# A recommendation tower on one core: an eighth one-hot field less in the last block, block 0's layer 1 behind a Gram tile, two pair moves on another queue, and transposes behind later one-hot fields

## The chip, the cores and the metric

The kernel runs on 1 core of one Trainium2 chip. Times are device microseconds (us) of that core. Most executions of one kernel agree within 0.3%.

## The reference

For each of 2048 samples, 26 table rows (128 numbers each) are looked up and set beside the sample's dense row. All pairs of the 27 vectors are multiplied (a Gram matrix), the upper triangle is kept, the dense row is added, and three layers follow:

```python
e = jnp.stack([tbl_0[ids[:, 0]], ..., tbl_25[ids[:, 25]]], axis=1)
T = jnp.concatenate([dense[:, None, :], e], axis=1)
Z = jnp.einsum('bnd,bmd->bnm', T, T)
z = Z[:, iu0, iu1]                       # triu, k=1: 351 numbers
h = jnp.concatenate([z, r_dense], axis=1)
h = jnp.maximum(h @ W_top1 + b_top1, 0.0)   # 479 -> 512
h = jnp.maximum(h @ W_top2 + b_top2, 0.0)   # 512 -> 256
y = h @ W_top3                              # 256 -> 1
```

Ten of the tables have 1000 rows, seven 1250, eight 12500 and one 125000.

## The kernel before

The samples are worked in eight blocks of 256, each in two halves of 128. A field reaches the tile `fieldsT` (dimension on the partitions, fields and samples beside them) in one of two ways.

*Gathered fields.* GpSimd issues one indirect DMA per field and half (L359), into `rows`. TensorE turns four fields at a time with the identity (`transposes`, L381), into one of two PSUM tiles `turned`; ScalarE (L547) and VectorE (L737) copy them out by turns (`fields_out`): of the five groups of a first half, groups 0, 2 and 4 go to ScalarE, 1 and 3 to VectorE. The gather of the next block into the same place waits for the transposes.

*One-hot fields.* For nine of the tables of 1000 rows, which are kept in SBUF in a high and a low part, VectorE compares the sample's row number with all row numbers (`onehot_half`, L719 and L727), and TensorE multiplies the result with the table (`onehots`, L394): 16 matmuls of 256 columns per field, into one of two PSUM banks `layer`. ScalarE copies the bank out (`onehots_out`, L554). `ONEHOTS` gives the number of one-hot fields of each block; the rest are gathered.

*The Gram matrices.* A block has eight Gram tiles of 32 samples (`grams`, L408; 8 matmuls of 4 samples, 16 in the records, since each goes in two passes), four for each half, in two PSUM tiles by turns. ScalarE (L596) and VectorE (L782) copy each into `gram` (`gram_out`). When the four tiles of a half are out, nine DMAs (`move_pairs`, L265) move the triangle into `pairs`; `gram` may be written again by tile 4 when the first half's moves have landed. ScalarE rounds the pairs to a high part (`pairs_high`, L582), VectorE subtracts for the low part (`pairs_low`, L760), and layer 1 of the block (L427 to L429, 48 matmuls) runs one block later, its outputs copied at L605. Layers 2 and 3 (L461, L469) of block n-1 stand among the Gram tiles of block n.

Each engine works its own list in order; only semaphores tie them. TensorE's order from block 2 on is a loop over the one-hot fields k = 0 to 8 with transposes in it, layer 1 of the block before, then for the second half a transpose group and a Gram tile by turns, layer 2, Gram tile 4, layer 3, Gram tile 5, then what is done early for the next block, Gram tiles 6 and 7. Early are two one-hot fields (`EARLY_ONEHOTS`) and, with `EARLY` = 2, the first two transpose groups:

```python
for k in range(max(TG[n] - EARLY, ONEHOTS[n])):      # L486
    if EARLY_ONEHOTS[n] <= k < ONEHOTS[n]:
        onehots(n, k)
    if k + EARLY < TG[n]:
        transposes(n, 0, k + EARLY)
```

In block 0 the order is written out. Block 1 has four early one-hot fields (two of them set aside in `h2`), and a loop of one field and one transpose group for each of five groups. SyncE's queue holds the loads, all moves but those of the last block (which SyncE, GpSimd and ScalarE share), and the stores. `PARTS`, `MOVES` and `LAST_ACT` are lists of what is split or moved where.

## Time and profile before

| | |
|---|---|
| median of 3 runs | 399.98 us (399.6 to 400.79) |
| the profiled execution, its own time | 400.0 us |
| its span, first to last instruction | 398.2 us |
| TensorE (PE) busy | 367.1 us, 92% |
| GpSimd (POOL) busy | 278.2 us, 70% |
| VectorE (DVE) busy | 244.0 us, 61% |
| ScalarE (ACT) busy | 177.4 us, 45% |
| mean granted clock of TensorE | 0.983 |

The share of busy time is a mean over stages. A busy TensorE isn't one at its peak: matmuls are pipelined, so that a row's duration of one (289 ns) is more than the distance to the next. In the rows an engine's idle time stands in square brackets with what ended it; "issue" is time in which it waited for nothing that the profile shows. PE is TensorE's matmuls, PEld its weight loads, SPq and ACTq the DMA-issuing instructions of SyncE and ScalarE.

### The profile page before, as it was taken

How to read it: one execution, taken by the hardware profiler on the slowest of the kernel's cores; microseconds unless marked ns; L12 is line 12 of the kernel's file. 1: busy time of each engine (PE TensorE's matmuls, PEld its weight loads, DVE VectorE, ACT ScalarE, POOL GpSimd, SP SyncE). 2: the span in 40 equal slices, each digit the busy share in tenths (PEclk: the TensorE clock that was granted, in tenths of full speed). 3: DMA queues.
4: the chain of work that ended last, by engine and by line, in shares of the span. 5: the costliest groups of instructions: out<-in, count | busy, mean ns of one | idle time of the engine just before them, and what ended most of it. 6: DMA issues, size and time to landing. Idle time of an engine off the chain costs nothing.

```text
span 398.2 us, 7863 instructions
## 1 busy us (share of the span) xinstructions
PE 367.1 (92%) x2976; PEld 354.2 (89%) x2976; DVE 244.0 (61%) x502; ACT 177.4 (45%) x390; POOL 278.2 (70%) x287
## 2 busy tenths in 40 slices
PE   0867997979989999999999999999999999999976
PEld 0867996979889999999999999999999999999965
DVE  4999756667249681797349681797349681752420
ACT  3551534625264363544364363544364363544422
POOL 6787778777777777777777777777777777760320
PEclk9998998989999999999999999999999999999989
DMA  7976223342324423252224323262224323220110
GB/s 259 321 256 200 60 70 110 90 159 53 85 57 124 134 58 80 61 189 60 69 68 121 139 56 83 65 192 54 71 66 121 137 58 82 63 58 2 22 20 0
DMA packets 22530, 39.55 MB, mean 99 GB/s; under 512 B 6954, under 2 KB 14415, under 8 KB 22494
## 3 DMA queue, kind: packets, MB, share of 16 engines
q0 software_dynamic: 9184, 18.00, 17.1%
q1 hardware_dynamic: 13170, 21.00, 16.3%
q8 instruction: 24, 0.39, 0.4%
q14 instruction: 12, 0.10, 0.1%
q10 hardware_dynamic: 140, 0.07, 0.1%
HBM read 35.94 MB, written 0.01 MB: 90 GB/s over the span
## 4 chain that ended last, share of the span: by engine, by line
PE 71%; POOL 12%; issue 6%; ACT 5%; DMA 4%; SPq 1%; DVE 0%; ACTq 0%
PE layer L394 28%; PE gram_ps L408 22%; POOL rows L359 12%; PE layer L461 5%; PE turned L381 4%; PE layer L427 3%; PE layer L429 3%; PE layer L428 3%; DMA h<-in_tables 3%; ACT fieldsT L554 2%; ACT gram L596 1%; DMA pairs<-rows 1%; ACT fieldsT L547 1%; PE layer L469 1%; DMA rows<-in_table,gather_ids 1%
## 5 line engine op out<-in xcount | busy, mean ns | idle before, releaser
L359 POOL DMA_INDIRECT rows<-in_table,gather_ids x272 | 271.6, 999 | 84.1 <-issue 80.8
L394 PE MATMUL layer<-onehot,table_hi 128*128 128x256 f32 x576 | 143.0, 289 | 18.4 <-DVE table_lo L787 9.8
L394 PE MATMUL layer<-onehot,table_lo 128*128 128x256 f32 x576 | 140.2, 284 | 0.0
L394 PEld LDWEIGHTS layer<-onehot,table_hi 128*128 128x128 f32 x576 | 110.5, 192 | 21.2 <-issue 18.0
L408 PE MATMUL gram_ps<-fieldsT 128*122 128x104 f32 x1024 | 119.5, 271 | 3.3 <-ACT gram L596 2.0
L408 PEld LDWEIGHTS gram_ps<-fieldsT 128*122 128x122 f32 x1024 | 115.7, 189 | 7.0 <-issue 4.2
L394 PEld LDWEIGHTS layer<-onehot,table_lo 128*128 128x128 f32 x576 | 110.6, 192 | 0.0
L719 DVE TENSOR_SCALAR onehot<-ids_all,row_number 128x513 fp32r<-128x513 int32 (+1 forms) x168 | 97.4, 647 | 4.5 <-PE layer L394 1.8
L596 ACT ACTIVATE gram<-gram_ps 26x208 f32<-26x208 f32 x180 | 60.7, 337 | 69.0 <-PE gram_ps L408 37.7
L554 ACT ACTIVATE fieldsT<-layer 128x256 f32<-128x256 f32 x70 | 43.9, 634 | 66.0 <-PE layer L394 58.8
L727 DVE TENSOR_SCALAR onehot<-ids_all,row_number 128x512 fp32r<-128x512 int32 (+1 forms) x152 | 65.2, 483 | 8.3 <-DMA ids_all<-in_ids_t 3.1
L782 DVE COPY gram<-gram_ps 26x208 f32<-26x208 f32 x60 | 20.5, 358 | 75.7 <-PE gram_ps L408 42.3
L381 PE MATMUL turned<-ident,rows 128*128 128x128 f32 x272 | 42.0, 275 | 1.3 <-DMA rows<-in_table,gather_ids 1.1
L737 DVE COPY fieldsT<-turned 128x512 f32<-128x512 f32 (+1 forms) x40 | 25.9, 648 | 26.3 <-PE turned L381 25.3
L381 PEld LDWEIGHTS turned<-ident,rows 128*128 128x128 f32 x272 | 32.3, 144 | 2.4 <-DMA rows<-in_table,gather_ids 2.4
L461 PE MATMUL layer<-h,w_sb 128*128 128x256 f32 x128 | 28.9, 379 | 0.0
L547 ACT ACTIVATE fieldsT<-turned 128x512 f32<-128x512 f32 (+1 forms) x40 | 27.5, 686 | 2.4 <-PE turned L381 1.7
L427 PE MATMUL layer<-pairs_hi,w_hi 126*128 126x256 f32 (+1 forms) x84 | 24.3, 290 | 2.5 <-DVE pairs L760 2.5
L461 PEld LDWEIGHTS layer<-h,w_sb 128*128 128x128 f32 x128 | 23.7, 190 | 2.9
L605 ACT ACTIVATE h<-layer,b_sb 128x256 f32<-128x256 f32 x28 | 13.3, 475 | 29.0 <-PE layer L429 29.0
L429 PE MATMUL layer<-pairs_hi,w_lo 126*128 126x256 f32 (+1 forms) x84 | 24.2, 288 | 0.0
L428 PE MATMUL layer<-pairs,w_hi 126*128 126x256 f32 (+1 forms) x84 | 24.0, 286 | 0.0
(69 smaller groups left out, 210.4 us busy)
## 6 DMA issues: line engine op xcount, KB each, us to landing
ids_all<-in_ids_t SPq DMA_DIRECT2D x8, 778.5 KB
rows<-in_table,gather_ids POOLq DMA_INDIRECT x272, 2.7
ids_all<-in_ids_t SPq DMA_DIRECT2D x8, 519.0 KB, 4.2
gram<-in_tables SPq DMA_DIRECT2D x7, 512.0 KB, 5.6
h<-in_tables SPq DMA_DIRECT2D x2, 512.0 KB, 7.5
denseT<-in_dense SPq DMA_DIRECT2D x8, 128.0 KB, 2.4
h<-in_w SPq DMA_DIRECT2D x4, 256.0 KB, 3.0
pairs<-gram SPq DMA_DIRECT2D x15, 39.0 KB
```

Source lines behind the costliest of these rows:

```text
L359: eng.indirect_dma_start(rows[:, h, f, :], None, gather_tables[f], bass.IndirectOffsetOnAxis(ap=gather_ids[:, n * TB + h, f:f + 1], axis=0))\
L381: mm = eng.transpose(turned_ps[t % 2][:, at:at + P], rows[:, h, f, :], ident[:, :])
L394: mm = eng.matmul(bank(use)[:, 0:BS], part[:, f, half * HC + c, :], onehot[:, u % RING, half * HC + c, f % UNIT * BS:(f % UNIT + 1) * BS], ...
L408: mm = eng.matmul(gram_ps[m % 2][0:GM, g, 0:QUADS * NI], left, right, start=True, stop=True)
L427: eng.matmul(ps, w_hi, hi, start=(first and k == tiles[0]), stop=False)
L428: eng.matmul(ps, w_hi, lo, start=False, stop=False)
L429: mm = eng.matmul(ps, w_lo, hi, start=False, stop=(last and k == tiles[-1]))
L461: mm = eng.matmul(bank(use)[:, 0:BS], w2_sb[:, k, c * P:(c + 1) * P], h1[:, k, :], start=(k == 0), stop=(k == C1 - 1))
L554: eng.activation(fieldsT[:, :, :, NI - f].rearrange("p (h g) q -> p h q g", g=GR), layer_ps[k % 2][:, 0:BS].rearrange("p (h q g) -> p h q ...
L596: eng.activation(to, of, ACT.Copy).then_inc(gram_out_act, 1)
L719: mm = eng.tensor_scalar(onehot[:, u % RING, c, 0:ROWS_OF * row] .rearrange("p (r s) -> p r s", s=row), indices[:, :, 0:row], row_number[: ...
L727: eng.tensor_scalar(onehot[:, u % RING, c, 0:size], ids_all[:, j * PAIR:j * PAIR + size], row_number[:, c:c + 1], None, ALU.is_equal)
```

## The change

1. `ONEHOTS` of the last block is 8 in place of 9. Its ninth one-hot field is gathered there: 18 gathers a half, two fields in transpose group 4.
2. Block 0's first nine moves: the two largest (`FIRST_ACT`) are issued by ScalarE, behind its copies of Gram tile 3, and count on a semaphore of their own.
3. Layer 1 of block 0 and its copies stand behind Gram tile 0 of block 1. So the first transpose group of block 1's second half stands ahead of it too.
4. From block 2 on no transposes are early. The groups 0 to 4 of the first half stand behind the one-hot fields k = 0, 1, 3, 4, 5 (`GROUP_BEHIND`; fields 0 and 1 themselves are still early), where groups 2, 3, 4 stood behind k = 0, 1, 2.

```diff
-ONEHOTS = (9, 9, 9, 9, 9, 9, 9, 9)
+ONEHOTS = (9, 9, 9, 9, 9, 9, 9, 8)
...
-    EARLY, EARLY_AT, LAYER3_AT = 2, NG - 2, NH + 1
+    EARLY_AT, LAYER3_AT = NG - 2, NH + 1
+    GROUP_BEHIND = {0: 0, 1: 1, 3: 2, 4: 3, 5: 4}
+    PAIRS_HIGH_AT = 5
...
+        FIRST_ACT, FIRST_SP = MOVES[:2], MOVES[2:]
...
+        def first_moved(eng, n):
+            eng.wait_ge(pairs_moved[0], 16 * (len(MOVES) * (n + 1) - len(FIRST_ACT)))
+            if n == 0:
+                eng.wait_ge(pairs_moved_act, 16 * len(FIRST_ACT))
...
@block.sync
-                move_pairs(eng, n, 0, MOVES, pairs_moved[0])
+                move_pairs(eng, n, 0, MOVES if n else FIRST_SP, pairs_moved[0])
...
@block.tensor
-                    for k in range(max(TG[n] - EARLY, ONEHOTS[n])):
-                        if EARLY_ONEHOTS[n] <= k < ONEHOTS[n]:
+                    for k in range(ONEHOTS[n]):
+                        if k >= EARLY_ONEHOTS[n]:
                             onehots(n, k)
-                        if k + EARLY < TG[n]:
-                            transposes(n, 0, k + EARLY)
-                if n == 1:
-                    eng.wait_ge(weights_loaded, 16 * N_WEIGHTS)
-                    eng.wait_ge(lo_made, NU)
-                if n > 0:
+                        if k in GROUP_BEHIND:
+                            transposes(n, 0, GROUP_BEHIND[k])
+                if n > 1:
                     layer1(n - 1)
...
                         if m < NH:
                             grams(n, [m])
+                        if n == 1 and m == 0:
+                            eng.wait_ge(weights_loaded, 16 * N_WEIGHTS)
+                            eng.wait_ge(lo_made, NU)
+                            layer1(0)
                         if m < TG[n] - 1:
                             transposes(n, 1, 1 + m)
...
                 if 0 < n < NB - 1:
-                    for g in range(EARLY):
-                        transposes(n + 1, 0, g)
                     for f in range(EARLY_ONEHOTS[n + 1]):
                         onehots(n + 1, f)
...
@block.scalar
                     gram_out(0, 3)
+                    move_pairs(eng, 0, 0, FIRST_ACT, pairs_moved_act)
                     for g in range(2, TG[0]):
                         fields_out(0, 1, g)
...
```

ScalarE's and VectorE's lists take the same order for their copies, and those that waited for all nine first moves of block 0 wait by `first_moved`. Three places in the order of instructions follow (the line numbers of the changed kernel are higher by 7 to 13; `gram_ps` is a Gram tile in PSUM, `turned` a transposed group, `layer` a bank, `h` the activations).

ScalarE in block 0, from the copies of Gram tile 3 on, before:

```order
L596 ACTIVATE gram<-gram_ps 26x26x8 [waits gram_made]
L596 ACTIVATE gram<-gram_ps 26x26x8 x2
L547 ACTIVATE fieldsT<-turned 128x4x32x4 [waits turned]
L625 ACTIVATE w_hi<-h 128x512 [waits unit_loaded9]
L625 ACTIVATE w_hi<-h 128x512 [waits unit_loaded10]
```

and now:

```order
L609 ACTIVATE gram<-gram_ps 26x26x8 [waits gram_made]
L609 ACTIVATE gram<-gram_ps 26x26x8 x2
L270 DMA pairs<-gram 26x3x128 [waits gram_out_dve,gram_out_act]
L270 DMA pairs<-gram 23x3x128
L559 ACTIVATE fieldsT<-turned 128x4x32x4 [waits turned]
```

The two moves stand ahead of the copy of a transpose group and of two splits of w1.

ScalarE in block 1, from its last one-hot copies on, before (TensorE's own list mirrors it: what is copied here is made there in this order):

```order
L554 ACTIVATE fieldsT<-layer 128x2x4x32 [waits bank_made] x2
L547 ACTIVATE fieldsT<-turned 128x4x32 [waits turned]
L582 ACTIVATE pairs_hi<-pairs 126x512 [waits pairs_moved1,pairs_moved0]
L582 ACTIVATE pairs_hi<-pairs 124x256
L605 ACTIVATE h<-layer,b_sb 128x256 [waits bank_made,weights_loaded]
L605 ACTIVATE h<-layer,b_sb 128x256 [waits bank_made] x3
L596 ACTIVATE gram<-gram_ps 26x26x8 [waits pairs_moved1,gram_made]
```

and now:

```order
L566 ACTIVATE fieldsT<-layer 128x2x4x32 [waits bank_made] x2
L559 ACTIVATE fieldsT<-turned 128x4x32 [waits turned]
L595 ACTIVATE pairs_hi<-pairs 126x512 [waits pairs_moved1,pairs_moved_act,pairs_moved0]
L595 ACTIVATE pairs_hi<-pairs 124x256
L609 ACTIVATE gram<-gram_ps 26x26x8 [waits pairs_moved1,gram_made,weights_loaded]
L609 ACTIVATE gram<-gram_ps 26x26x8 x2
L618 ACTIVATE h<-layer,b_sb 128x256 [waits bank_made] x4
```

The Gram tile's copies have gone ahead of layer 1's.

ScalarE from block 2's last Gram copies into block 3's one-hot loop, before:

```order
L547 ACTIVATE fieldsT<-turned 128x4x32x4 [waits gram_made,turned]
L596 ACTIVATE gram<-gram_ps 26x26x8 [waits gram_made]
L596 ACTIVATE gram<-gram_ps 26x26x8 x2
L554 ACTIVATE fieldsT<-layer 128x2x4x32 [waits gram_made,bank_made]
L596 ACTIVATE gram<-gram_ps 26x26x8 [waits gram_made]
L596 ACTIVATE gram<-gram_ps 26x26x8 x2
L547 ACTIVATE fieldsT<-turned 128x4x32x4 [waits turned]
L554 ACTIVATE fieldsT<-layer 128x2x4x32 [waits bank_made] x2
L547 ACTIVATE fieldsT<-turned 128x4x32 [waits turned]
L554 ACTIVATE fieldsT<-layer 128x2x4x32 [waits bank_made] x3
```

and now:

```order
L609 ACTIVATE gram<-gram_ps 26x26x8 [waits gram_made]
L609 ACTIVATE gram<-gram_ps 26x26x8 x2
L566 ACTIVATE fieldsT<-layer 128x2x4x32 [waits gram_made,bank_made]
L609 ACTIVATE gram<-gram_ps 26x26x8 [waits gram_made]
L609 ACTIVATE gram<-gram_ps 26x26x8 x2
L559 ACTIVATE fieldsT<-turned 128x4x32x4 [waits gram_made,turned]
L566 ACTIVATE fieldsT<-layer 128x2x4x32 [waits bank_made] x3
L559 ACTIVATE fieldsT<-turned 128x4x32x4 [waits turned]
L566 ACTIVATE fieldsT<-layer 128x2x4x32 [waits bank_made] x2
L559 ACTIVATE fieldsT<-turned 128x4x32 [waits turned]
```

The transpose group ahead of the last two Gram tiles (group 0) has gone behind them, and groups 2 and 4 behind later one-hot fields.

## Rows read from the trace of the kernel before

**Rows 1.** The page: TensorE's busy time, share of the span, instructions.

```profile
PE 367.1 (92%) x2976; PEld 354.2 (89%) x2976; DVE 244.0 (61%) x502; ACT 177.4 (45%) x390; POOL 278.2 (70%) x287
```

**Rows 2.** Stretches: from:to us, busy per engine (instructions), granted clock, DMA share, GB/s.

```profile
57.00:84.00 27.00, 21.32 (x167) 20.81 (x168) 18.32 (x42) 12.22 (x28) 21.37 (x19) 0.94 0.44 133
84.80:88.20 3.40, 3.40 (x18) 3.40 (x18) 3.40 (x6) 0.95 (x2) 2.48 (x4) 0.52 0.17 39
137.20:181.90 44.70, 44.63 (x375) 43.31 (x374) 28.99 (x60) 20.84 (x47) 34.24 (x35) 1.00 0.33 94
385.00:388.40 3.40, 3.38 (x16) 3.38 (x17) 0.00 (x0) 0.47 (x1) 0.00 (x0) 0.50 0.00 0
```

**Rows 3.** The chain of waits, in order of time: start us, us, what.

```profile
54.97 0.95 POOL rows L359
...
115.39 2.51 DMA rows<-in_table,gather_ids
118.28 1.90 PE layer L394 x16
...
153.51 0.87 PE turned L381 x8
...
340.33 0.62 ACT fieldsT L554
...
342.81 0.49 ACT fieldsT L554
```

**Rows 4.** TensorE in order of time: start us, us, instruction, [idle before <-releaser].

```profile
24.09 0.35 PE L394 MATMUL layer<-onehot,table_hi 128*128 128x256 f32 x1 [2.15 <-issue]
...
63.06 5.31 PE L408 MATMUL gram_ps<-fieldsT 128*122 128x104 f32 x32 [1.97 <-ACT gram L596]
...
83.29 0.36 PE L427 MATMUL layer<-pairs_hi,w_hi 126*128 126x256 f32 x1 [2.48 <-DVE pairs L760]
...
96.97 0.60 PE L381 MATMUL turned<-ident,rows 128*128 128x128 f32 x4
...
106.75 1.50 PE L381 MATMUL turned<-ident,rows 128*128 128x128 f32 x7
...
115.80 1.23 PE L381 MATMUL turned<-ident,rows 128*128 128x128 f32 x7
...
143.57 0.60 PE L381 MATMUL turned<-ident,rows 128*128 128x128 f32 x4
...
385.02 0.58 PE L427 MATMUL turned<-pairs_hi,w_hi 126*128 126x256 f32 x1 [2.02 <-DVE pairs L760]
```

**Rows 5.** GpSimd's gathers in order of time.

```profile
65.77 2.02 POOL L359 DMA_INDIRECT rows<-in_table,gather_ids  x1 [0.30 <-issue]
68.10 2.38 POOL L359 DMA_INDIRECT rows<-in_table,gather_ids  x1 [0.30 <-issue]
...
78.95 0.95 POOL L359 DMA_INDIRECT rows<-in_table,gather_ids  x1 [0.31 <-issue]
...
94.16 0.94 POOL L359 DMA_INDIRECT rows<-in_table,gather_ids  x1 [0.30 <-issue]
...
137.29 0.94 POOL L359 DMA_INDIRECT rows<-in_table,gather_ids  x1 [0.30 <-issue]
...
168.15 1.15 POOL L359 DMA_INDIRECT rows<-in_table,gather_ids  x1 [0.30 <-issue]
```

**Rows 6.** VectorE at the first long gather.

```profile
66.02 1.66 DVE L727 TENSOR_SCALAR onehot<-ids_all,row_number 128x512 fp32r<-128x512 int32 x4
```

**Rows 7.** Issues of moves, and ScalarE and TensorE at steady Gram tiles.

```profile
53.25 7.44 SPq L265 DMA_DIRECT2D pairs<-gram  x9
...
156.25 2.14 ACT L596 ACTIVATE gram<-gram_ps 26x208 f32<-26x208 f32 x6 [4.21 <-DMA pairs<-gram]
...
158.01 3.56 PE L408 MATMUL gram_ps<-fieldsT 128*122 128x104 f32 x32
...
377.89 2.15 ACTq L265 DMA_DIRECT2D pairs<-rows  x2
```

More of the change, by code:

```diff
@@ L96, in dlrm_tower @@
     LAST_OF_UNIT = [(n, min(UNIT * (u + 1), ONEHOTS[n]) - 1) for n in range(NB) for u in range(UNITS[n])]
-    EARLY, EARLY_AT, LAYER3_AT = 2, NG - 2, NH + 1
+    EARLY_AT, LAYER3_AT = NG - 2, NH + 1
+    GROUP_BEHIND = {0: 0, 1: 1, 3: 2, 4: 3, 5: 4}
+    PAIRS_HIGH_AT = 5
+    assert sorted(GROUP_BEHIND.values()) == list(range(max(TG))) and max(GROUP_BEHIND) < min(ONEHOTS)
     ASIDE = 2
@@ L648, in _ @@
                 else:
-                    for k in range(max(TG[n] - EARLY, ONEHOTS[n])):
-                        if 0 < k < ONEHOTS[n]:
+                    for k in range(ONEHOTS[n]):
+                        if k > 0:
                             onehots_out(n, k)
-                        if k + EARLY < TG[n]:
-                            fields_out(n, 0, k + EARLY)
-                        if k == ONEHOTS[n] - 4:
+                        if k in GROUP_BEHIND:
+                            fields_out(n, 0, GROUP_BEHIND[k])
+                        if k == PAIRS_HIGH_AT:
                             pairs_high(n - 1)
@@ L657, in _ @@
                     eng.wait_ge(weights_loaded, 16 * N_WEIGHTS)
-                if n > 0:
+                if n > 1:
                     for c in range(C1):
@@ L677, in _ @@
                             gram_out(n, m)
+                        if n == 1 and m == 0:
+                            for c in range(C1):
+                                layer1_out(0, c)
                         if m < TG[n] - 1:
@@ L684, in _ @@
                     gram_out(n, m)
-                if 0 < n < NB - 1:
-                    for g in range(EARLY):
-                        fields_out(n + 1, 0, g)
                 for m in range(EARLY_AT, NG):
@@ L823, in _ @@
                     dense_field(n)
-                    for k in range(max(TG[n] - EARLY, ONEHOTS[n])):
+                    for k in range(ONEHOTS[n]):
                         if k + ahead < 2 * UNITS[n]:
                             onehot_half(n, k + ahead)
-                        if k + EARLY < TG[n]:
-                            fields_out(n, 0, k + EARLY)
+                        if k in GROUP_BEHIND:
+                            fields_out(n, 0, GROUP_BEHIND[k])
                     pairs_low(n - 1)
@@ L868, in _ @@
                     gram_out(n, m)
-                if n < NB - 1:
-                    for g in range(EARLY):
-                        fields_out(n + 1, 0, g)
                 for m in range(EARLY_AT, NG):
```

13 lines of the change are left out of this document (7 added, 6 removed).

## The prediction

> **What bounds the kernel.** I read the page first: TensorE is busy for 367.1 of 398.2 us [rows 1]. The table of stretches says where the rest lies: a whole block in the steady part, 44.7 us, holds 44.63 us of TensorE work at the full clock [rows 2], so from block 2 on TensorE is the bound. The idle time lies in the start, in blocks 0 and 1, and in the tail. The chain of waits names what is behind it: from 54.97 to 115.39 us it runs through nothing but GpSimd's gathers and ends in a landing that TensorE waits for [rows 3]. A gather takes 1.25 us start to start, lands 2.51 us after its start [rows 3], and a block has 34, so 42.5 us of gathers stand against 44.7 us of TensorE. GpSimd is late at first. Long gathers included (34.24 us busy for 35 in the steady block, 1.2 more than 35 of 0.94 [rows 2]), it still gains about 1 us a block.
>
> The TensorE rows show the waits themselves [rows 4]: 1.97 us at 63.06 (a Gram tile's eviction, held up by the pair moves), 2.48 us at 83.29 (layer 1 of block 0, for the split pairs), and transposes at 106.75 and 115.80 that wait for gathers. Each of the waits of 1.97, 2.48 and 2.02 us [rows 4] is followed within 1.5 us by a spell at 1.2 GHz instead of 2.4; two of the spells are 84.80 to 88.20 and 385.00 to 388.40 [rows 2]. Such a spell of 3.4 us does 1.7 us of work, so it costs 1.7 us where TensorE is the bound.
>
> **Part 1: two moves to ScalarE's queue (block 0).** SyncE issues nine moves in 7.44 us [rows 7], 0.83 us each. Seven take 5.8, so the last lands 1.65 us earlier. ScalarE issues its two in about 2.15 us, as it does at the end of the kernel [rows 7]; behind them on its engine are one eviction of transposes and two splits of w1, which nothing reads for several us. The 1.97 us wait shrinks to 0.3 and the clock spell behind it may go: TensorE could be 1.65 to 3.6 us earlier at 69 us.
>
> **Part 2: layer 1 of block 0 behind Gram tile 0 of block 1.** Four transposes and a Gram tile, 0.44 + 1.69 us (half of the two-tile stretch in [rows 7]), now come ahead of the split pairs' wait: up to 2.1 us of the 2.48 filled.
>
> **What becomes of both.** Little. Count the gathers. The 55th (78.95 us [rows 5]) completes the first transpose group of block 1's second half; it lands at 81.5. Before, that group came behind layer 1; now it stands ahead of layer 1 on TensorE's queue and holds it until 81.5. Then 0.44 + 1.69 + 5.7 (48 matmuls of layer 1 at 1.90 us per 16 [rows 3]) + 0.44 + 1.69 lead to 91.5. The 67th gather starts at 94.16 [rows 5], lands at 96.67, and the fourth group needs it. TensorE reached that group at 96.97 before [rows 4]: 0.3 us of slack. So parts 1 and 2 together are worth **0.3 us**, whatever they save upstream: the time turns into waits for gathers. A clock spell after the long idle before 81.5 fits in the remaining slack (96.67 − 95.4 with it).
>
> **Part 3: GpSimd's own pace.** In that stretch some gathers take much longer than 0.94: 2.02 us at 65.77, 2.38 at 68.10 [rows 5], and each ends 0.1 us after a group of VectorE comparisons has ended (66.02 + 1.66 [rows 6]). From 57 to 84 us 18 gathers and the end of a 19th are busy for 21.37 us [rows 2], some 4 more than at 0.94 each; the four comparison groups there have 3.3 of it (these two gathers 1.08 and 1.44, the two others 0.4 each). A steady block loses only 1.2 in all [rows 2], at 168.15 for one 0.2 [rows 5]. Part 1 moves these groups by 1.65 us against gathers that keep a 1.25 us beat, so the overlap is drawn again. Ends: 2.1 us less (the steady cost), 3.9 us more (each group of 1.66 to 1.94 us blocks fully: 7.2 − 3.3). The steady rows are far the more numerous; I take half way to them, **−1.0 us**, which TensorE gets in full, since it is waiting there.
>
> **Part 4: transposes behind later one-hot fields.** At block 1's end the eight early transposes at 106.75 took 1.81 us instead of 0.87 [rows 3, 4], as gathers were landing; they go from there: −1.8. Behind the last Gram tile ScalarE needs 3.1 us for field 0's eviction, a Gram eviction, a transpose eviction and field 1's (the chain at 340.33 to 343.3 [rows 3]) before the third one-hot field of the loop can take its bank; before, the nine transposes with two gather waits made 4.1 of it. −1.0. The nine transposes of groups 2 to 4 come behind it now, with their gathers long landed: +1.0. Together **−1.8 us**. The gathers allow this: the 101st (137.29) lands at 139.8 and TensorE reached its group at 143.57, 3.8 us later, of which 2.1 are used.
>
> In steady blocks this part costs. The 3.1 us of ScalarE stay as they were, but the one transpose of group 4 that lay under them is now outside: +0.11 each, four blocks, **+0.4**. And the eight transposes that stood ahead of Gram tile 6 leave: TensorE reached it at 158.01 [rows 7], now at 157.14, while the eviction that it needs ends at 156.25 + 2.14/2 = 157.3. A new wait of 0.2 us, five block ends: **+0.9**. What is late there is SyncE's chain of nine moves, and nothing in the change shortens it in these blocks.
>
> **Part 5: eight one-hot fields in the last block.** 16 matmuls go, −1.90 [rows 3]. Two transposes come, +0.22. The eviction of group 4, on which the Gram tiles of the second half wait, grows from one field to two: +0.1. GpSimd has two gathers more, 2.5 us; the 3.8 us by which gathers were ahead in block 2 have grown by about 1 us a block to some 8 or 9 in block 7, of which the sum below uses 3.4: covered. Two evictions and eight comparisons less on the other engines are off the path. **−1.6 us.** The tail is the same work; I leave its clock spell in.
>
> **Sum:** −0.3 −1.0 −1.8 +0.4 +0.9 −1.6 = −3.4 us. The profiled execution took 400.0 us (span 398.2 and 1.8 around it), its like the median of 399.98. Forecast: 396.6 us.
>
> **Rivals.** A measurement here can tell about 0.3% (1.2 us) from no change.
> - *The head gives all it promises.* Were gathers early enough, parts 1 and 2 would bring 1.65 to 3.6 and 2.1 us in place of 0.3: about 392. Against it: the 67th gather would have to start over 3 us earlier, and all that gathers lose between 57 and 84 us is some 4 us. Chance 0.04.
> - *The tail keeps its clock.* The 2.02 us idle ahead of 385.02 [rows 4] stays, but the idle of 2.15 us ahead of 24.09 [rows 4] brought no spell. Without it 1.7 us less: 394.9. Chance 0.12.
> - *A clock spell in block 1 that isn't hidden.* Two waits for gathers, before 81.5 and 96.67, may each bring a spell; the second falls where TensorE is the bound again: +1.7, 398.3. Chance 0.14.
> - *The gain is handed back by waits.* If the Gram wait of part 4 is 0.5 us in place of 0.2, since SyncE's chain varies by some tenths, and GpSimd gets nothing back in part 3, then 396.6 + 1.5 + 1.0 = 399.1. The change would not do what it says in steady blocks. Chance 0.14.
> - *Slower: comparisons block gathers.* If each of the four comparison groups in block 0 catches a gather at its start, GpSimd loses 3.9 us more than before. TensorE, already waiting for the 67th gather, takes that in full: part 3 is +3.9 in place of −1.0, and 401.5 comes out. It decides from an extra 2.4 us on. For it: the two gathers at 65.77 and 68.10 did just that [rows 5, 6]. Against it: the steady blocks show all such groups at 1.2 us. Chance 0.06.
>
> The Trainium skill, SBUF — State Buffer, section "SBUF: two separate sides", has a rule that speaks for the last one: VectorE in a two-port mode and GpSimd take a shared port pair as an exclusive lock for the whole instruction, and the loser blocks fully. By that rule taken strictly a gather could lose every group, with the time of the last rival; the trace agrees at 65.77 and 68.10, and does not at 168.15, where a gather of 1.15 us lies across a group of the same kind.
>
> **Numbers.** The forecast itself has 0.50, with its own range 395.2 to 398.0. The whole range takes in the tail's clock at the low end and the handed-back gain at the high end: 394.6 to 399.3. Faster by over 0.3% (below 398.8): nearly all of the forecast, both fast rivals, most of the clock rival, a little of the fourth: 0.77. Within 0.3%: 0.16. Slower: 0.07.
>
> **What would show it.** In the new trace: SyncE's first run of moves has seven in about 5.8 us and the Gram wait at 61 us is under 0.5 us; TensorE then waits for gathers before the first group and before the fourth group of block 1's second half, and ends that block's Gram tile 3 no more than 1.5 us earlier than before. The waits near 108 and 118 us are gone. From block 2 to block 6 the period is 44.9 to 45.1 us in place of 44.67, with a short wait ahead of Gram tile 6. The last block has 6 one-hot fields in its loop, and is 1.5 us shorter. Wrong would be: no wait for gathers in block 1; a period of 44.67 or below; a gather wait in block 2's second half; a different number of half-clock spells behind 90 us.

## The result, and the profile after

The changed kernel takes 397.13 us (median of 9 runs, 395.54 to 398.04) where the kernel before took 400.79 us beside it on the same chip (9 runs, 398.76 to 401.8). The ratio is 0.9927, with a 95% interval of 0.9908 to 0.9947: 0.5 to 0.9% faster, which the forecast of 396.6 had right. The profiled execution took 396.37 us with a span of 394.5, 3.7 us under that of before (398.2).

Where the 3.7 us came from is read by laying the two chains of waits beside each other. A stretch that does the same work in both has the same marks: layer 2 of block 0, the first transposes of a second half, the two Gram tiles of the end. The chain of the changed kernel (start us, us, what):

```profile
57.87 3.01 DMA pairs<-gram
62.06 3.67 PE gram_ps L421 x32
...
74.19 7.08 DMA rows<-in_table,gather_ids
81.40 1.62 PE turned L394 x5
...
97.30 0.62 PE turned L394 x4
...
99.72 3.46 PE layer L474 x16
...
135.93 0.44 PE turned L394 x4
...
315.74 0.44 PE turned L394 x4
...
358.77 0.44 PE turned L394 x4
...
368.11 7.06 PE gram_ps L421 x64
```

The same marks in the chain of before stand at 99.36 (layer 2), 137.35, 316.01, 360.69 and 369.97 us:

| stretch, by the chain's marks | before | after | difference | forecast |
|---|---|---|---|---|
| start to layer 2 of block 0 (parts 1 to 3) | 99.36 | 99.72 | +0.4 | −1.3 |
| to block 2's second half (part 4, first time) | 37.99 | 36.21 | −1.8 | −1.8 |
| four blocks to block 6's second half (part 4, steady) | 178.66 | 179.81 | +1.15 | +1.1 |
| to block 7's second half (part 5, and one block end of part 4) | 44.68 | 43.03 | −1.65 | −1.4 |
| its Gram tiles 0 to 3 | 9.28 | 9.34 | +0.1 | 0 |
| the tail | 28.2 | 26.4 | −1.8 | 0 |
| span | 398.2 | 394.5 | −3.7 | −3.4 |

In this profile the middle four rows came as forecast, though the second of them for another reason than the forecast's (below). The head did not give its 1.3 us, and the tail gave 1.8 us that were not in the forecast.

**The head.** TensorE in order of time (start us, us, instruction, [idle before <-releaser]):

```profile
62.06 3.66 PE L421 MATMUL gram_ps<-fieldsT 128*122 128x104 f32 x32 [1.47 <-ACT gram L609]
...
81.40 1.62 PE L394 MATMUL turned<-ident,rows 128*128 128x128 f32 x5 [3.36 <-DMA rows<-in_table,gather_ids]
...
97.14 0.78 PE L394 MATMUL turned<-ident,rows 128*128 128x128 f32 x4
```

SyncE's queue, the seven moves of block 0's first half, the nine of its second, and the loads of block 2's row numbers:

```profile
52.74 5.82 SPq L270 DMA_DIRECT2D pairs<-gram  x7
...
67.53 7.29 SPq L270 DMA_DIRECT2D pairs<-gram  x9
74.87 0.88 SPq L298 DMA_DIRECT2D ids_all<-in_ids_t  x2
```

Seven moves take 5.82 us, as worked out. But the last lands at 60.88 (57.87 + 3.01), 8.1 us after the first was issued. In the kernel before, VectorE's copy that waits for the nine moves started at 61.96, 8.7 us after the first was issued (53.25 [rows 7]). So landing comes only some 0.5 us sooner after the first issue, not 1.65, and the Gram wait is still 1.47 us, not 0.3. Then comes the wait for gathers that the prediction placed before 81.5: 3.36 us, to 81.40. The reader should look at which gather it is. It started at 74.19, the last of the first half, and took 7.08 us to land, where a gather of before took 2.51 [rows 3]. The stretches show what was in its way (from:to us, busy per engine, granted clock, DMA share, GB/s):

```profile
57.00:84.00 27.00, 21.41 (x171) 20.30 (x171) 17.03 (x40) 12.39 (x28) 21.31 (x19) 0.95 0.42 129
78.00:79.00 1.00, 0.04 (x1) 0.00 (x0) 0.00 (x0) 0.60 (x1) 0.70 (x2) 1.00 0.99 384
79.00:80.00 1.00, 0.00 (x0) 0.00 (x0) 0.00 (x0) 0.00 (x0) 0.73 (x1) 1.00 0.93 390
81.50:88.00 6.50, 6.50 (x29) 5.90 (x30) 5.27 (x9) 2.12 (x6) 4.98 (x6) 0.50 0.23 56
...
315.60:358.70 43.10, 42.93 (x360) 41.64 (x359) 20.67 (x44) 19.99 (x46) 32.84 (x34) 1.00 0.25 65
382.80:386.00 3.20, 3.17 (x26) 3.18 (x27) 0.00 (x0) 0.95 (x2) 0.00 (x0) 1.00 0.00 0
```

One spell at half clock is gone: behind the Gram wait of 1.97 us the kernel before had one from 64.2 to 67.6 us, behind the 1.47 us there is none. The stretch from 58 to 72 us, before and after:

```profile
58.00:72.00 14.00, 11.27 (x86) 10.93 (x85) 9.61 (x23) 6.46 (x17) 11.30 (x9) 0.88 0.34 99
58.00:72.00 14.00, 11.78 (x104) 11.44 (x103) 10.90 (x28) 8.22 (x20) 11.26 (x10) 1.00 0.35 101
```

The two loads of row numbers (1.3 MB) are issued at 74.87, behind the second run of moves, 2.7 us earlier than before. From 78 to 80 us they keep the DMA engines 93 to 99% busy. Behind the wait TensorE runs at 1.2 GHz for 6.5 us and more, two spells in a row, where before it had one of 3.4 at this place [rows 2]. Counted over the head, from the start to 90 us, both profiles have three.

GpSimd itself was no faster. From 57 to 84 us it is busy for 21.31 us with 19 gathers, against 21.37 [rows 2]. The long gathers are there again, at other places:

```profile
63.79 2.33 POOL L372 DMA_INDIRECT rows<-in_table,gather_ids  x1 [0.30 <-issue]
66.43 2.46 POOL L372 DMA_INDIRECT rows<-in_table,gather_ids  x1 [0.30 <-issue]
...
74.19 1.80 POOL L372 DMA_INDIRECT rows<-in_table,gather_ids  x1 [0.30 <-issue]
...
80.03 0.94 POOL L372 DMA_INDIRECT rows<-in_table,gather_ids  x1 [0.30 <-issue]
...
95.02 0.95 POOL L372 DMA_INDIRECT rows<-in_table,gather_ids  x1 [0.30 <-issue]
```

VectorE's groups of comparisons at the first two of them, and a copy behind:

```profile
64.34 1.65 DVE L741 TENSOR_SCALAR onehot<-ids_all,row_number 128x512 fp32r<-128x512 int32 x4
...
66.41 1.66 DVE L741 TENSOR_SCALAR onehot<-ids_all,row_number 128x512 fp32r<-128x512 int32 x4
68.25 0.47 DVE L757 COPY fieldsT<-denseT 128x256 f32<-128x256 f32 x1 [0.19 <-issue]
```

The gather of 63.79 ends 0.13 us after the group that began behind it (65.99), the one of 66.43, 0.17 us after the copy (68.72).

The 67th gather starts at 95.02, lands some 2.5 us later, and TensorE takes up the fourth group at 97.14 as it lands.

**The steady part.** A block still is TensorE work from end to end. An eviction is a copy out of PSUM. The one that Gram tile 6 of block 2 needs, and that tile:

```profile
154.90 2.15 ACT L609 ACTIVATE gram<-gram_ps 26x208 f32<-26x208 f32 x6 [4.29 <-DMA pairs<-gram]
```

```profile
156.01 2.17 PE L421 MATMUL gram_ps<-fieldsT 128*122 128x104 f32 x18
```

ScalarE has waited 4.29 us for the moves and is half done (154.90 + 2.15/2) at 155.98, and the tile starts at 156.01. The last one-hot matmul ahead of it starts at 155.61. Such matmuls start 0.12 us apart, so some 0.3 us is wait, against the forecast of 0.2.

But block 2 is the only block that has it. The same two at the end of block 3:

```profile
199.25 2.15 ACT L609 ACTIVATE gram<-gram_ps 26x208 f32<-26x208 f32 x6 [3.35 <-DMA pairs<-gram]
```

```profile
201.08 1.00 PE L421 MATMUL gram_ps<-fieldsT 128*122 128x104 f32 x8
```

ScalarE is half done at 200.33, 0.75 us before the tile, which starts 0.12 us behind the last one-hot matmul: no wait. The ends of blocks 4 to 6 are the same (tile 1.65 to 1.77 us behind the eviction's start, where block 2 has 1.11).

**The tail.** The wait ahead of the last layer 1 is 1.73 us where it was 2.02 [rows 4], and no half-clock spell follows: 382.80 to 386.00 us shows a granted clock of 1.00, where 385.00 to 388.40 showed 0.50 [rows 2].

```profile
382.82 0.39 PE L440 MATMUL turned<-pairs_hi,w_hi 126*128 126x256 f32 x1 [1.73 <-DVE pairs L774]
```

From the start of the last layer 1 to the end of the span it takes 11.7 us, with the spell 13.2. So 1.5 us of the tail's 1.8 is that spell, and 0.3 the shorter wait. The mean granted clocks of the nine runs say how common this is. They lie on levels: 0.983 in five runs, 0.987 in three (the profiled one, with three spells, is one of them) and 0.996 in one. A step of 0.004 is one spell of 3.4 us at half clock. The median run has 0.983, one spell more than the profiled run.

### The profile page after: what moved, and what is told of

It is laid out like the page before. It is cut to its first block, busy times and chain, and to the rows that moved or that the text cites. A ratio compares the mean times of both kernels' runs of the same rounds, so it can differ in the third digit from the quotient of the medians.

```text
span 394.5 us, 7825 instructions
## 1 busy us (share of the span) xinstructions
PE 364.6 (92%) x2962; PEld 351.4 (89%) x2962; DVE 240.4 (61%) x494; ACT 175.2 (44%) x389; POOL 284.3 (72%) x289
## 4 chain that ended last, share of the span: by engine, by line
PE 79%; ACT 6%; DMA 6%; issue 4%; SPq 3%; POOL 1%; DVE 1%; ACTq 0%
PE layer L407 29%; PE gram_ps L421 27%; PE turned L394 6%; PE layer L474 5%; PE layer L440 3%; PE layer L442 3%; PE layer L441 3%; SPq L270 3%; ACT gram L609 3%; DMA rows<-in_table,gather_ids 2%; ACT fieldsT L566 2%; DMA gram<-in_tables 1%; DMA pairs<-gram 1%; ACT fieldsT L559 1%; DMA pairs<-rows 1%
## 5 line engine op out<-in xcount | busy, mean ns | idle before, releaser
L372 POOL DMA_INDIRECT rows<-in_table,gather_ids x274 | 277.7, 1014 | 84.8 <-issue 80.8
L407 PEld LDWEIGHTS layer<-onehot,table_hi 128*128 128x128 f32 x568 | 108.9, 192 | 21.5 <-issue 17.6
L407 PEld LDWEIGHTS layer<-onehot,table_lo 128*128 128x128 f32 x568 | 109.0, 192 | 0.0
L733 DVE TENSOR_SCALAR onehot<-ids_all,row_number 128x513 fp32r<-128x513 int32 (+1 forms) x160 | 94.6, 655 | 3.3 <-PE layer L407 1.4
L741 DVE TENSOR_SCALAR onehot<-ids_all,row_number 128x512 fp32r<-128x512 int32 (+1 forms) x152 | 65.4, 485 | 7.9 <-DMA ids_all<-in_ids_t 2.8
L394 PE MATMUL turned<-ident,rows 128*128 128x128 f32 x274 | 43.4, 278 | 3.4 <-DMA rows<-in_table,gather_ids 3.4
L751 DVE COPY fieldsT<-turned 128x512 f32<-128x512 f32 (+2 forms) x40 | 26.0, 651 | 25.5 <-PE turned L394 23.9
L559 ACT ACTIVATE fieldsT<-turned 128x512 f32<-128x512 f32 (+2 forms) x40 | 27.6, 689 | 6.2 <-PE turned L394 5.7
```

What stands on the lines that cost most here:

```text
L372: eng.indirect_dma_start(rows[:, h, f, :], None, gather_tables[f], bass.IndirectOffsetOnAxis(ap=gather_ids[:, n * TB + h, f:f + 1], axis=0))\
L394: mm = eng.transpose(turned_ps[t % 2][:, at:at + P], rows[:, h, f, :], ident[:, :])
L407: mm = eng.matmul(bank(use)[:, 0:BS], part[:, f, half * HC + c, :], onehot[:, u % RING, half * HC + c, f % UNIT * BS:(f % UNIT + 1) * BS], ...
L733: mm = eng.tensor_scalar(onehot[:, u % RING, c, 0:ROWS_OF * row] .rearrange("p (r s) -> p r s", s=row), indices[:, :, 0:row], row_number[: ...
L741: eng.tensor_scalar(onehot[:, u % RING, c, 0:size], ids_all[:, j * PAIR:j * PAIR + size], row_number[:, c:c + 1], None, ALU.is_equal)
```

## The experiments

All were timed beside the kernel before. Intervals are of 95%. What a difference in one profile is worth is limited: this kernel and three of those below have the same order up to layer 1 of block 1, and it starts at 130.04, 130.15, 129.29 and 130.99 us in them. GpSimd's start differs too: the 9th gather starts at 15.04 us in the profile of the change, but 1.2 to 1.4 us earlier in most of the others (the last section shows why).

**Part 1 undone**

```diff
-        FIRST_ACT, FIRST_SP = MOVES[:2], MOVES[2:]
+        FIRST_ACT, FIRST_SP = [], MOVES
...
```

> The changed kernel with all nine first moves of block 0 on SyncE's queue again. Theory (gathers bound the head: the fourth transpose group of block 1's second half waits for the 67th gather): within 0.5 us of the changed kernel; the Gram wait at 61 us grows by 0.5 to 1 us and the wait for gathers at 78 to 81 us shrinks by as much or more. Rival (TensorE's own waits count): 1.5 to 3 us slower.

397.41 us, ratio 0.9946 (0.9922 to 0.997). The Gram wait is 1.93 us in place of 1.47, the gather wait after it 3.01 in place of 3.36, and layer 1 of block 1 starts at 130.04 us in both. What part 1 saves at 61 us is waited away at 81. The two heads aren't on equal terms, though: here the 9th gather starts at 13.71 in place of 15.04, and TensorE reaches the fourth group after the 67th gather has landed, so that the time doesn't hang on that gather.

**Part 2 undone**: layer 1 of block 0 ahead of block 1's Gram tile 0 again, on TensorE and ScalarE.

```diff
-                if n > 1:
+                if n == 1:
+                    eng.wait_ge(weights_loaded, 16 * N_WEIGHTS)
+                    eng.wait_ge(lo_made, NU)
+                if n > 0:
                     layer1(n - 1)
...
```

> The changed kernel with layer 1 of block 0 ahead of block 1's second half again. Theory: within 0.5 us of the changed kernel, since TensorE meets the 67th gather near 97 us either way. Rival (the Gram tile really fills a wait): 2 us slower. Second rival (layer 1 was held by the gathers ahead of it): faster by up to 1 us.

396.97 us, 0.9927 (0.9899 to 0.9955): the same ratio as with part 2. The wait for the split pairs is back, 2.17 us at 82.89, behind 3.45 us for gathers at 80.42. Layer 1 of block 1 starts at 130.55.

**Parts 1 and 2 both undone**, parts 4 and 5 kept (the two edits above).

> The changed kernel without parts 1 and 2: all nine first moves on SyncE's queue, layer 1 of block 0 ahead of block 1's second half; parts 4 and 5 stay. Theory (parts 1 and 2 are worth next to nothing, since TensorE meets the gathers of block 1 near 97 us either way): within 0.5 us of the changed kernel, 397.1 us; with the load of row numbers later again, the wait near 80 us for gathers is shorter than 3 us. Rival (parts 1 and 2 each hide the other's worth, and only without both it shows): 1.5 us or more slower.

396.52 us, 0.9939 (0.9915 to 0.9963), beside 0.9927 with all parts: 0.5 us apart with an uncertainty of over 1 us (by the medians it is 0.6 us the other way), so parts 1 and 2 are worth nothing that can be measured. TensorE's rows:

```profile
80.20 0.36 PE L438 MATMUL layer<-pairs_hi,w_hi 126*128 126x256 f32 x1 [2.48 <-DVE pairs L768]
...
96.19 0.33 PE L392 MATMUL turned<-ident,rows 128*128 128x128 f32 x1 [1.05 <-DMA rows<-in_table,gather_ids]
```

Here the 2.48 us wait of [rows 4] stands unmended, and the gathers end the later wait at 96.19. Layer 1 of block 1 starts at 128.72, earlier than in any profile that has parts 1 and 2 and neither of the edits to the head below; a single spell follows the 2.48 us, where the change has two behind its 3.36.

**Two gathers more at block 1's start**, into a place that nothing else uses at that time (the same work otherwise)

```diff
+                    if n == 1 and h == 0:
+                        for _ in range(2):
+                            eng.indirect_dma_start(rows[:, _, NG_MAX - 1, :], None, gather_tables[0], ...)\
+                               .then_inc(extra, 16)
```

> The changed kernel with two more gathers (to a place that nothing reads before the last block) ahead of block 1's on GpSimd, 2.5 us of its time. Theory (gathers bound TensorE in block 1): layer 2 of block 0 starts 2.5 us later, the whole 2 to 2.5 us slower. Rival (gathers have slack, as their rows are waited for only once): under 1 us slower.

398.19 us, 0.9973 (0.9947 to 1.0), 1.1 us more than the changed kernel's median, 1.8 by the ratios: less than the 2 to 2.5 expected, though the profile's head has it in full. Layer 1 of block 1 starts at 132.75 in place of 130.04: 2.7 us for gathers that cost GpSimd 2.5 (in both profiles the 9th gather starts at 15.04, so they stand on equal terms). The waits are all for gathers:

```profile
81.24 0.82 PE L402 MATMUL turned<-ident,rows 128*128 128x128 f32 x2 [4.42 <-DMA rows<-in_table,gather_ids]
...
100.34 0.33 PE L402 MATMUL turned<-ident,rows 128*128 128x128 f32 x1 [0.97 <-DMA rows<-in_table,gather_ids]
```

Time added to GpSimd is passed on in full. That is why parts 1 and 2 could not pay where the 67th gather is the last to come. It isn't always. In eight of the 14 profiles, this one and that of the change among them, layer 2 of block 0 starts 4.4 to 4.6 us behind the start of the 67th gather, which is its landing and the work behind it. In the other six, the kernel before among them, it is 5.0 to 6.3: there TensorE, with its waits and half-clock spells, is later than the gather, and a saving on GpSimd alone isn't passed on in full.

**A pause in every group of comparisons.** VectorE compares two one-hot fields in one instruction, four comparisons for a half. Of the two such pairs of fields of a block that L741 compares (in blocks 1 to 7), only the first has a drain (`eng.drain()`, an instruction without work of its own) in the middle of the four. Here the second has it too.

```diff
-                        if n > 0 and j == APART_UNITS and c % HC == HC // 2:
+                        if n > 0 and c % HC == HC // 2:
                             eng.drain()
```

> The changed kernel with a VectorE drain in the middle of two more groups of four comparisons of each block from block 1 on (halves 6 and 7). Theory (long comparison groups block gathers, and the gathers bound TensorE up to 97 us): the two gathers of 2.3 to 2.5 us near 64 and 66 us shrink to 1.4 or less, the 67th gather starts 1 to 2 us earlier, and so does everything behind it; 1 to 1.5 us faster. Rival (TensorE's half-clock spells and not the gathers set the time at 97 us): gathers earlier, TensorE's layer 2 start in block 1 unchanged.

395.28 us, 0.9912 (0.9879 to 0.9945): not apart from 0.9927 by this time alone, but the rows are clear. The gathers that were 2.33 and 2.46 us are

```profile
62.90 1.25 POOL L372 DMA_INDIRECT rows<-in_table,gather_ids  x1 [0.31 <-issue]
...
65.71 1.37 POOL L372 DMA_INDIRECT rows<-in_table,gather_ids  x1 [0.30 <-issue]
```

From the 35th gather to the 67th it takes 41.91 us, where it took 44.18 before and 44.06 with the change. The other two kernels with the drains (below) have 41.89 and 42.08. Eight others without the drains have 43.49 to 44.45, so the saving of some 2.2 us is the drains'. Layer 1 of block 1 starts at 128.98, 1.1 us earlier, with a 9th gather as late as in the profile of the change. Layer 2 of block 0 starts 1.7 us earlier (97.86 against 99.56), no longer right behind the 67th gather, and 0.5 us of that is lost again ahead of a Gram tile at 109.70 that waits for an eviction. So the comparisons do stretch the gathers, and part of the head's loss was there to be had, but moving the groups against the gathers, which is all that the change does, does not get it.

**The row numbers of block 2 apart**: one load ahead of the second half's moves of block 0, the other behind the first half's of block 1, in place of both at 74.87.

```diff
+                if n != 1:
...
+                if n == 1:
+                    eng.wait_ge(onehot_ready, 2 * UNITS_BEFORE[2])
+                    load_ids(2, 1)
                 eng.wait_ge(dense_split, n + 1)
                 load_dense(n + 1)
+                if n == 0:
+                    eng.wait_ge(onehot_ready, 2 * (UNITS_BEFORE[1] + APART_UNITS))
+                    load_ids(2, 0)
                 move_pairs(eng, n, 1, MOVES, pairs_moved[1])
```

> The changed kernel with block 2's row numbers loaded in two parts that don't meet the gathers of block 1: the first before the moves of block 0's second half, the second behind the moves of block 1's first half. Theory (the wait of 3.0 to 5.3 us near 80 us is a landing that the load of row numbers holds up, 7 us in place of 2.5): the wait falls under 2.5 us, ends 1 to 1.5 us earlier, one half-clock spell in place of two follows, but TensorE then waits for the 67th gather: layer 2 in block 1 no more than 0.5 us earlier. Rival (the landing is late for another reason): the wait of 3 us and more stays.

395.75 us, 0.9911 (0.9885 to 0.9937). The long landing is gone: the DMA share from 78 to 80 us is 0.22 to 0.23, gathers land in 2.5 us. But the wait stayed. It is now four waits of 0.86, 0.78, 0.89 and 0.98 us, the last two of which are

```profile
80.40 0.48 PE L401 MATMUL turned<-ident,rows 128*128 128x128 f32 x1 [0.89 <-DMA rows<-in_table,gather_ids]
...
81.86 0.48 PE L401 MATMUL turned<-ident,rows 128*128 128x128 f32 x1 [0.98 <-DMA rows<-in_table,gather_ids]
```

The last is for the 55th gather (start 79.18, landing 2.5 us on). So the prediction's own reason for the wait, that gather, holds; the 7.08 us landing hid it and came out at nearly the same time. This expectation missed.

**Both of these edits**

> The changed kernel with the row numbers apart and the comparison groups apart. Theory (with the comparisons apart the gathers no longer bound block 1, TensorE's wait near 80 us with its spells does): layer 1 of block 1 starts 0.5 to 1.5 us earlier than with the comparisons apart alone (128.98 us there). Rival (the 67th gather is the bound still): unchanged within 0.3 us.

395.38 us, 0.9886 (0.9859 to 0.9913). The wait near 80 us is down to 0.35 us with no spell behind it. Three of 0.29, 0.94 and 0.94 us at 91.95 to 94.48 follow, again for gathers, and now the spell comes behind these:

```profile
95.70:99.00 3.30, 3.30 (x14) 2.94 (x13) 1.23 (x4) 1.01 (x3) 2.68 (x3) 0.50 0.23 65
```

Layer 1 of block 1 starts at 128.63, 0.35 us earlier than with the drains alone, though the 9th gather starts 1.3 us earlier here (13.71 against 14.98). The 0.5 to 1.5 us expected did not come; a spell of 3.4 us at half clock can cost 1.7.

**Part 4 undone** in all blocks: two transpose groups early, the others behind k = 0, 1, 2, in TensorE's, ScalarE's and VectorE's lists.

```diff
+    EARLY = [2 if n in (2, 3, 4, 5, 6, 7) else 0 for n in range(NB + 1)]
+    BEHIND = [{0: 2, 1: 3, 2: 4} if EARLY[n] else GROUP_BEHIND for n in range(NB)]
...
+                    for g in range(EARLY[n + 1]):
+                        transposes(n + 1, 0, g)
...
```

> The changed kernel with two transpose groups of every next first half early again (all blocks from 2 on). Theory: the waits for gathers near 108 and 118 us come back (+1.8 us and some more, as gathers are about 1 us later now), and every block period falls from 44.95 to 44.67 us (-1.1 to -1.4 us over blocks 2 to 6): in sum 0.5 to 1 us slower than the changed kernel. Rival (the period is GpSimd's doing, not the order's): period stays at 44.9, 2 us slower.

397.97 us, 0.9947 (0.9928 to 0.9967), 0.8 us more than with part 4 by medians and by ratios, as expected, but the intervals overlap. The waits for gathers near 108 and 118 us are back:

```profile
108.25 0.33 PE L396 MATMUL turned<-ident,rows 128*128 128x128 f32 x1 [0.60 <-DMA rows<-in_table,gather_ids]
...
118.30 0.33 PE L396 MATMUL turned<-ident,rows 128*128 128x128 f32 x1 [0.94 <-DMA rows<-in_table,gather_ids]
```

Layer 1 of block 0 to that of block 1 takes 46.27 us in place of 43.88. The steady blocks go the other way: 44.63 to 44.69 us each, against 44.79 to 45.17.

**Part 4 for block 2 alone**, the early order from block 3 on.

> The changed kernel with the late transposes for block 2 alone; blocks 3 to 7 take their first two groups early, as before. Theory (the late order costs some 0.15 us a block in steady blocks: the one transpose no longer covered, and a short Gram wait): block period 44.67 in place of 44.8, so 0.6 to 1 us faster than the changed kernel, with no wait for gathers near 108 and 118 us. Rival (the period follows GpSimd): no difference.

397.37 us, 0.9947 (0.9928 to 0.9965): no gain over the changed kernel, where 0.6 to 1 us was expected. Three of four steady blocks are at 44.63 to 44.69 us, as expected, but the first takes 46.14. The early groups of block 3 now wait for gathers:

```profile
162.74 0.33 PE L396 MATMUL turned<-ident,rows 128*128 128x128 f32 x1 [0.98 <-DMA rows<-in_table,gather_ids]
```

GpSimd is not yet far enough ahead there. The late order is needed once more, for block 3.

**Part 5 undone**

```diff
-ONEHOTS = (9, 9, 9, 9, 9, 9, 9, 8)
+ONEHOTS = (9, 9, 9, 9, 9, 9, 9, 9)
```

> The changed kernel with nine one-hot fields in the last block again. Theory: the last block is 1.65 us longer and nothing else moves: 1.65 us slower. Rival (the last block's end is set elsewhere): no change.

400.34 us, 1.001 (0.9987 to 1.0033): the whole gain is gone. This kernel is parts 1 to 4 alone, for which the prediction's terms have −1.8 us; the interval goes from −0.5 to +1.3 us. In its profile part 4's gain at block 2 is there (layer 2 of block 0 to that of block 1 takes 45.05 us in place of 46.60), but the head is 1.1 us later than before and the steady blocks are 0.9 longer. In the profiles the last block takes 44.80 us in place of 43.03, so 1.8 us is the field itself. The rest of the 3.2 us is head and tail: layer 1 of block 1 starts 0.9 later, though nothing ahead of it was changed, and the tail has its spell. TensorE ahead of the last layer 1, and the stretch behind it at 0.50:

```profile
385.76 0.58 PE L440 MATMUL turned<-pairs_hi,w_hi 126*128 126x256 f32 x1 [2.25 <-DVE pairs L774]
```

```profile
386.00:388.00 2.00, 2.00 (x10) 2.00 (x11) 0.00 (x0) 0.00 (x0) 0.00 (x0) 0.50 0.00 0
```

Of its 12 runs 11 have a mean clock of 0.983 or less; of the changed kernel's nine, five. How much of the 1.4 us beyond the field is the tail's spell, and why it comes oftener here, this doesn't settle. The opposite, part 5 alone on the kernel before, was not run.

**The tail's wait filled**: 14 matmuls, whose result is overwritten, between the last layer 3 and the last layer 1.

```diff
+            wait_bank(("layer2", NB - 1, 0))
+            for _ in range(14):
+                eng.matmul(bank(("layer2", NB - 1, 0))[:, 0:BS], w1_hi[:, TRIO, 0:P], dense_hi[:, :],
+                           start=True, stop=True)
             last_layer1()
```

> The changed kernel with 14 more matmuls of TensorE in the wait ahead of the last layer 1, into a bank that is overwritten later. Theory (whether a half-clock spell follows the tail's wait depends on where the wait falls, and costs 1.7 us): no run has the spell, all runs lie at the lower of the two levels seen, about 396.0 to 396.5 us, median 0.7 to 1 us lower than the changed kernel. Rival (the tail's level has another cause): the same spread as before, or up to 0.2 us more for the matmuls.

396.12 us (runs from 394.95 to 396.54), 0.9915 (0.9891 to 0.9939), 1.0 us less than the changed kernel by the medians, though the intervals overlap. The wait of 1.73 us is gone and the clock stays at 1.00:

```profile
379.76 1.92 PE L549 MATMUL layer<-dense_hi,w_hi 128*128 128x256 f32 x14
```

None of its six runs is at 0.983, five of the changed kernel's nine were. That fits a tail that always keeps its clock. Only the profiled run shows where its spells lay.

**All together**: both edits on the head, the late order for blocks 2 and 3 alone, the filled tail.

> The changed kernel with the row numbers apart, the comparison groups apart, the tail filled, and the late transposes for blocks 2 and 3 alone. Theory (all effects stand beside each other): 1.5 us from the comparisons, 0.8 in the mean from the tail, 0.6 from blocks 4 to 7, 0.5 to 1 from the row numbers once the gathers are earlier: median 393.5 to 394.3 us, some 1.6% under the kernel before. Rival (the gathers again take part of it, early groups of block 4 wait): 395 us.

393.25 us (runs from 392.56 to 395.56), 0.9861 (0.9829 to 0.9893): faster than both kernels, by 1.4% than the one before and outside the interval of the changed one. Its 57 to 84 us, against the row of after:

```profile
57.00:84.00 27.00, 23.61 (x200) 22.70 (x199) 20.84 (x45) 13.73 (x32) 20.87 (x21) 1.00 0.35 105
```

Two gathers more in less busy time, 29 matmuls more, and no spell. Layer 1 of block 1 starts at 126.68, 3.4 us earlier than with the change. Not all of this is the edits' doing: GpSimd's 9th gather starts 1.3 us earlier (13.72), and the kernel with both head edits alone, with its spell at 95.7, has 128.63. From there on the two profiles are level (222.9 us to the last block's layer 1 in both). So the 0.6 us expected of the early order in blocks 4 to 7 did not come. In the first of these blocks the early groups wait 0.75 us for a gather (at 203.11), as its rival had it. In the later ones the chains of this kernel and of the one with part 4 undone show a second loss, at the six one-hot fields of one loop in block 5:

```profile
249.86 11.90 PE layer L416 x96
```

```profile
254.38 11.63 PE layer L409 x96
```

That is 0.27 us, and the two last steady blocks are 0.3 us longer than there (44.95 and 44.93 against 44.68 and 44.65). The likely reason is that the drains make the comparisons later and TensorE waits for them; no run isolates it.

## Why the prediction was right, point by point

**What bounds it.** Shown: from block 2 on TensorE. In the head GpSimd bounds it in eight of 14 profiles, that of the change among them (two gathers of 2.5 us cost 2.7 there); in the other six TensorE with its half-clock spells comes later than the 67th gather. The prediction has only the gathers.

**Parts 1 and 2, −0.3.** Right: nothing that can be measured, by three undone kernels. Both named waits came, at 81.40 and, with no slack, at 97.14. The step on part 1 that "the 1.97 us wait shrinks to 0.3" failed. It took the 1.65 us saved in issuing as time saved in landing, but the last landing of seven moves comes 8.1 us after the first issue, where nine took 8.7. It cost nothing, since the gathers took the rest anyway.

**Part 3, −1.0.** This term failed. The prediction took half way between the old loss and the steady one; measured was 44.06 against 44.18 us from the 35th gather to the 67th, −0.1. The loss sits at one place, the two groups of comparisons without a drain near 64 to 68 us, and goes with them: in each of the eleven profiles without more drains the gathers between 61 and 72 us take 2.6 to 3.2 us more in all than 0.94 us each, wherever the groups stand against them (with the drains 0.8 to 0.9), while after 100 us no gather takes over 1.6 us. So the steady blocks, half of which the prediction took, say nothing of this place. (The steady loss of 1.2 us that it names is 1.3 by its own rows, 34.24 − 35 × 0.94.) In the profiled execution GpSimd had moreover fallen 1.2 us behind by its 9th gather (15.04 against 13.80), 0.9 of it at one gather that met a group of comparisons, long before any change, and was 1.0 us behind at the 35th. Of the 14 profiles here four have that, and the rest don't. Where the 67th gather is the last to come, it costs the head that microsecond. The late start isn't the whole of the miss: five profiles with this head have layer 2 of block 0 start at 98.78 to 100.27 us, where the kernel before has 99.20, and three of them started in time.

**The clock in block 1.** "A clock spell after the long idle before 81.5 fits in the remaining slack" missed the second spell: 6.8 us at half clock cost 3.4 and used up all slack. With the late GpSimd and the 1.0 us of part 3 that didn't come, −1.3 became +0.4; how much each of these took isn't shown.

**Part 4, −1.8 then +0.4 and +0.9.** −1.8 between layer 2 and block 2's second half: right. The +0.4 for the steady blocks is right too: the two blocks that have nothing else take 44.79 and 44.85 us in place of 44.67. The +0.9 failed. The prediction read ScalarE's eviction in block 2 (156.25 [rows 7]), which starts 1.8 us ahead of its tile, and took it for all blocks. In the same trace of before it starts 2.1 to 2.4 us ahead at the ends of blocks 3 to 6, and 1.9 (0.87 of transposes that leave and 1.07 of half an eviction) is enough for no wait. So the new wait came once, 0.3 us in block 2. That this profile still has the +1.15 forecast (+0.4 and 0.7) is by chance: blocks 2 and 3 took 45.17 and 45.01 us, and beyond block 2's wait nothing here shows why. In nine other profiles with this order the same four blocks are 0.55 to 0.9 us longer than before. What this part gives at block 2 it gives back in part by block 6: the late order is worth its price only where gathers are late.

**Part 5, −1.6.** Right for the last block: −1.65 in the two profiles, and +1.77 when undone. By the whole time undoing it cost 3.2 us, and the 1.4 beyond the field stay open.

**The tail, 0.** Of what the prediction named as wrong, one came: the number of half-clock spells behind 90 us is none in place of one. The prediction left the spell in and gave a rival 0.12 for its absence. In the profiled run the rival happened (−1.8, of which 0.3 is a shorter wait and 1.5 the spell), in the median run, by its mean clock of 0.983, likely not. Of the ten profiles with this wait half have the spell, so 0.12 was too little. That is why the profile's sum (−3.7) looks like the forecast's (−3.4) although two terms are off by 1.7 and 1.8 with opposite signs: the right total of this profile owes something to that. The kernel with part 5 undone says the same from the other side: its −1.8 for parts 1 to 4 lies outside what was measured. Without the tail's gain this profile would have given 398.2 us, which is also where the slowest of the nine runs lie (398.04).

**The slower rival.** Comparisons catching more gathers: its mechanism is real, as the drains show, but the loss stayed what it was.

## What to carry to other kernels

When one engine works through a fixed list (here 34 gathers a block) and the bound engine waits for it, price every upstream saving by whether that list gets shorter; here two sound repairs of real waits, of 1.97 and 2.48 us, brought nothing, and a drain between comparisons, which looks like a loss, shortened the list by 2.2 us and the head by 1.7. Once the list is shorter, look at what the bound engine itself was late by. An order that hides a late producer is to be used in the blocks where the producer is late, and the cheaper order elsewhere, judged again after every other edit. And count the half-clock spells of several runs before adding up the terms of one profile: one spell is 1.5 to 1.7 us, as much as the best part of this change.

## What the runs showed of the hardware that was not expected

- **A gather's landing under other DMA traffic.** 7.08 us from start to landing while two loads of 1.3 MB in all kept the DMA engines at 0.93 to 0.99 (384 to 390 GB/s), and 6.33 us with the drains in; 2.5 us once the loads were elsewhere.
- **A gather is held for a run of comparisons, and a drain lets it in.** Without drains 2.33 and 2.46 us at groups of four comparisons of 0.4 us each, with them 1.25 and 1.37 at groups that take 1.83 and 1.93 us. The Trainium skill, SBUF — State Buffer, section "SBUF: two separate sides", has the lock last for one whole instruction. By that rule, taken strictly, a gather could get in between two comparisons of a group; at this place the rows show it held to the end of the group, and once of the copy behind it, unless a drain breaks the group. In the steady blocks it isn't so: of the gathers that overlap such a group in the kernel before, none takes over 1.27 us [rows 5 has one of 1.15]. What makes a group hold a gather to its end isn't shown.
- **GpSimd's start is not always the same, by one gather.** The 9th gather starts at 13.6 to 13.9 us in ten profiles and at 15.0 in four. Those four have a 5th gather of 1.81 to 1.90 us, where the ten have 0.94 to 0.95. In the four a group of comparisons starts at 9.26 to 9.31 us, 0.04 to 0.13 us ahead of the end that the gather would have had at 0.94; in the ten that group starts at 9.35 to 9.6, when the gather is through. The difference is still there at the 35th gather (49.8 to 50.0 against 50.9 to 51.0). The 5th gather before and after:

```profile
8.34 0.95 POOL L359 DMA_INDIRECT rows<-in_table,gather_ids  x1 [0.30 <-issue]
8.50 1.81 POOL L372 DMA_INDIRECT rows<-in_table,gather_ids  x1 [0.30 <-issue]
```

- **The half-clock spell of the tail depends on the run.** Ahead of the last layer 1, ten of the profiles have a wait of 1.68 to 1.77 us. In five of them a spell follows, and the time from there to the end is 1.4 to 1.5 us longer; in five none does. The two of 2.02 and 2.25 us were both followed by one. In block 1 the wait of 3.36 us was followed by two, one of 3.20 (part 4 undone) by one. Filling the tail's wait with matmuls left none behind it in either profile that had it; in one the clock falls again at 390.2 us, when TensorE's work is done.
